# Differences of maxima made by TensorE in PSUM, and a first level of maxima in one instruction

### What is the reference?

```python
w_m = (efeat @ W_msg + b_msg).reshape(E, in_f, -1)
w_a = (efeat @ W_attn + b_attn).reshape(E, in_f, -1)
h_src = feat[src][:, :, None]
e1 = w_m * h_src
e2 = w_a * h_src
seg_max = jax.ops.segment_max(e2, dst, num_segments=N)
ex = jnp.exp(e2 - seg_max[dst])
denom = jax.ops.segment_sum(ex, dst, num_segments=N)
attn = ex / denom[dst]
ft = jax.ops.segment_sum(e1 * attn, dst, num_segments=N)
return ft.sum(axis=1)
```

### What does the change do?

The old maximum minus the new one is no longer made by VectorE in SBUF with the mask added, but by TensorE in PSUM: an identity matmul adds the old maximum and a matmul by the negated identity subtracts the new. The mask becomes a bias of ScalarE's exponential, from a new column of the metadata, and that exponential stands behind the two others of its tile. The turned edge features have one PSUM buffer where they had two, which makes room for `gap`. The first level of the maxima is one instruction of 1024 elements that waits for all eight masks, where it was two of 512.

```diff
-MW = 12
+MW = 13
...
+                    v.tensor_scalar(mask(12, 1)[:, :, 0], pairs[:, :, 0], -3 * BIG, None, ALU.mult)
...
-            gap = tsb("gap", [GP, C])
+            nident = tsb("nident", [128, 128])
...
-            pt = st.enter_context(nc.psum_tensor("pt1", [128, 2, J, 128], BF16))
+            pt = st.enter_context(nc.psum_tensor("pt1", [128, J, 128], BF16))
+            gap = st.enter_context(nc.psum_tensor("gap", [128, C], F32))
...
                     if now:
                         n, b, r = now
-                        act.wait_ge(gap_done, n + 1)
-                        act.activation(corr[:, b % 4, :], gap[:, :], ACT.Exp).then_inc(corr_done, 1)
                         for half in range(2):
                             act.wait_ge(less, 2 * n + half + 1)
                             s = work[:, b % 4, half * H:(half + 1) * H, :, 0, :]
                             act.activation(s, s, ACT.Exp).then_inc(exped, 1)
+                        act.wait_ge(gap_done, n + 1)
+                        act.activation(corr[:, b % 4, :], gap[:, :], ACT.Exp, bias=word(b, FORGET)).then_inc(corr_done, 1)
...
                     if next_but_one:
                         n, b, r = next_but_one
                         pe.wait_ge(edge_in[b % 4], 16 * (2 * r + b // 4 + 1))
-                        wait(pe, et_copied, n - 1)
+                        wait(pe, et_copied, n)
                         for i in range(J):
-                            ins = pe.transpose(pt[0:KS, b % 2, i, :], edge[:, b, i, 0:EW - 1].bitcast(BF16)[:, 0:KS], identb[:, :])
+                            ins = pe.transpose(pt[0:KS, i, :], edge[:, b, i, 0:EW - 1].bitcast(BF16)[:, 0:KS], identb[:, :])
                         ins.then_inc(turned, 1)
                     if done:
...
                         total(done, 6)
+                    if now:
+                        n, b, r = now
+                        wait(pe, corr_done, n)
+                        pe.wait_ge(chain, MS * n + 5)
+                        pe.matmul(gap[:, :], ident[:, :], state[:, (b - 1) % 4, C:2 * C], start=True, stop=False)
+                        pe.matmul(gap[:, :], nident[:, :], state[:, b % 4, 0:C], start=False, stop=True).then_inc(gap_done, 1)
                     if ahead:
                         weigh(ahead, 4)
                         weigh(ahead, 5)
...
-                    v.wait_ge(masked, J * n + G4)
-                    v.tensor_tensor(out(0, 2), s[:, 0:2], s[:, 2:4], ALU.max)
+                    by_group = s.rearrange("p (g h) i o -> p g h i o", g=2)
                     v.wait_ge(masked, J * n + J)
-                    v.tensor_tensor(out(2, 4), s[:, 4:6], s[:, 6:8], ALU.max).then_inc(chain, 1)
+                    v.tensor_tensor(out(0, 4).rearrange("p (g h) i o -> p g (h i) o", g=2),
+                                    by_group[:, :, 0:2].rearrange("p g h i o -> p g (h i) o"),
+                                    by_group[:, :, 2:4].rearrange("p g h i o -> p g (h i) o"), ALU.max).then_inc(chain, 1)
...
                     v.wait_ge(chain, MS * n + 5)
-                    wait(v, corr_done, n)
-                    v.scalar_tensor_tensor(out=gap[:, :], in0=before, scalar=word(b, FIRST_NEG),
-                                           in1=first, op0=ALU.add, op1=ALU.subtract).then_inc(gap_done, 1)
```

More of the change, by code:

```diff
@@ L1005, in gnn @@
             MS = 5
-            FIRST_NEG, SECOND_NEG, KEEP, MASKS = 1, 2, 3, 4
+            FIRST_NEG, SECOND_NEG, KEEP, MASKS, FORGET = 1, 2, 3, 4, 12
             def tile(t, q, off):
@@ L1120, in body @@
                         wait(act, w_made, J * (n - 1))
-                        act.copy(et[:, b % 2, :, :], pt[0:KS, b % 2, :, :]).then_inc(et_copied, 1)
+                        act.copy(et[:, b % 2, :, :], pt[0:KS, :, :]).then_inc(et_copied, 1)
                     if now:
                         n, b, r = now
-                        act.wait_ge(gap_done, n + 1)
-                        act.activation(corr[:, b % 4, :], gap[:, :], ACT.Exp).then_inc(corr_done, 1)
                         for half in range(2):
@@ L1171, in total @@
                                          start=False, stop=i % G4 == G4 - 1, skip_group_check=True)
-                    done, ahead, next_but_one = tile(t, q, -1), tile(t, q, 1), tile(t, q, 2)
+                    done, now, ahead, next_but_one = tile(t, q, -1), tile(t, q, 0), tile(t, q, 1), tile(t, q, 2)
                     if done:
@@ L1213, in _ @@
                 v.sem_inc(w_used, 2)
+                v.tensor_scalar(nident[:, :], ident[:, :], -1.0, None, ALU.mult)
                 v.wait_ge(primed, 1)
```

### Where does the old version spend its time?

One profiled execution on the slowest core, in us unless ns is written; L12 is line 12 of the kernel. 1 busy time (PEld: TensorE's weight loads), 2 busy tenths in 40 slices (PEclk: granted clock), 3 DMA queues, 4 the chain that ended last, 5 costly groups with the idle time before them and its releaser, 6 DMA issues. The chain is left out here.

```text
span 5530.2 us, 71295 instructions
## 1 busy us (share of the span) xinstructions
PE 4260.1 (77%) x16467; PEld 2031.9 (37%) x16615; DVE 4792.0 (87%) x7846; ACT 2991.3 (54%) x7980; POOL 4120.3 (75%) x3679
## 2 busy tenths in 40 slices
PE   2377878788887787878888888888888888888880
PEld 1244444444444444443333333333333333333330
DVE  5687778777878787869999999999999999999996
ACT  1122222222222222227878778888877788888773
POOL 6777777777777777727777777777777777777745
PEclk6699999989999999968888888888888888888885
DMA  4233333333333333202222222222222222222224
GB/s 147 70 76 77 77 77 76 78 75 78 76 76 77 78 76 77 72 18 80 80 81 82 78 78 78 78 78 78 80 82 78 78 78 78 78 78 81 81 65 121
DMA packets 350920, 434.99 MB, mean 79 GB/s; under 512 B 172480, under 2 KB 252747, under 8 KB 350509
## 3 DMA queue, kind: packets, MB, share of 16 engines
q0 software_dynamic: 128160, 187.16, 15.1%
q1 hardware_dynamic: 222605, 246.47, 14.0%
HBM read 213.99 MB, written 219.18 MB: 78 GB/s over the span
## 5 line engine op out<-in xcount | busy, mean ns | idle before, releaser
L1080 POOL DMA_INDIRECT xg<-x1tab,edge x1712 | 2038.4, 1191 | 575.2 <-issue 573.3
L1170 PE MATMUL ps<-work,ident 128*128 128x512 f32 x3424 | 1922.7, 703 | 344.0 <-DVE work L1263 255.5
L628 POOL DMA_INDIRECT bg<-btab,mt x1568 | 1692.1, 1079 | 479.2 <-issue 475.4
L829 PE MATMUL pagg<-ohh,stt 128*128 128x512 bf16 x4557 | 1666.3, 404 | 314.7 <-DVE ohh L742 314.7
L830 PE MATMUL pagg<-ohh,stt 128*128 128x270 bf16 x4704 | 1379.5, 293 | 120.7 <-DVE ohh L742 115.0
L1170 PEld LDWEIGHTS ps<-work,ident 128*128 128x128 f32 x3424 | 750.4, 232 | 1196.4 <-issue 1043.8
L1222 DVE TENSOR_TENSOR work<-pw,xg 128x1024 f32<-128x1024 f32 x856 | 912.5, 1087 | 87.3 <-PE pw L1164 51.5
L786 ACT CAST joined<-rest 128x256 bf16<-128x256 f32 x196 | 79.7, 407 | 1559.6 <-DVE rest L712 1554.0
L829 PEld LDWEIGHTS pagg<-ohh,stt 128*128 128x128 bf16 x4704 | 484.0, 103 | 1104.1 <-DVE ohh L742 492.8
L1139 ACT ACTIVATE work<-work,mt 128x256 f32<-128x256 f32 x1712 | 723.0, 504 | 1.4 <-DVE work L1222 1.3
L1107 ACT ACTIVATE work<-pw,xg 128x32 f32<-128x32 f32 x3424 | 634.2, 338 | 69.2 <-issue 52.6
(11 more groups left out here) (264 smaller groups left out, 3660.5 us busy)
## 6 DMA issues: line engine op xcount, KB each, us to landing
ssum<-state SPq DMA_DIRECT2D x214, 512.0 KB, 2.7
smax<-state SPq DMA_DIRECT2D x214, 256.0 KB, 2.9
etab<-joined SPq DMA_DIRECT2D x389, 102.0 KB
xg<-x1tab,edge POOLq DMA_INDIRECT x1712, 2.4
bg<-btab,mt POOLq DMA_INDIRECT x1568
e<-in_edge_attr_dram SPq DMA_DIRECT2D x392, 32.0 KB
e<-in_edge_attr_dram SPq DMA_DIRECT2D x392, 16.0 KB
btab<-bst SPq DMA_DIRECT2D x7, 512.0 KB, 3.9
```

The source lines that it names most:

```text
L628: g.indirect_dma_start(bg[:, h, i, :], None, btab, bass.IndirectOffsetOnAxis(ap=mt[:, h, 0, i:i + 1], axis=0)).then_inc(gathered[h], 16)
L829: pe.matmul(pagg[:, 0, :], w, ohh[:, h, i, 0:CUT], start=False, stop=False, skip_group_check=True)
L1080: g.indirect_dma_start(xg[:, b % 4, i, :], None, x1tab, bass.IndirectOffsetOnAxis(ap=edge[:, b, i, EW - 1:EW], axis=0)).then_inc(x_in[b % ...
L1170: return pe.matmul(ps[:, i // G4, :], ident[:, :], work[:, b % 4, i, :, :, :].rearrange("p i a o -> p (i a o)"), start=False, stop=i % G4 ...
```

### How long did it take before?

| what | before |
|---|---|
| time, median of 3 | 5531.24 us (5530.03 to 5533.65) |
| the profiled execution, its own time | 5531.91 us |
| its span | 5530.2 us |
| granted TensorE clock, mean | 0.869 |
| VectorE busy | 4792.0 us (87%) |
| TensorE matmul busy | 4260.1 us (77%) |
| GpSimd busy | 4120.3 us (75%) |
| ScalarE busy | 2991.3 us (54%) |
| `work` differences, 128x1024 f32 on VectorE, one | 1218 ns |
| first level of the maxima, 128x512 f32 on VectorE, one (two per tile) | 685 ns |
| totals, 128x512 f32 matmul instructions (16 per tile), one | 703 ns |

### Did it help?

The edit cost 1.0% of the run time.

The changed kernel took 5589.69 us (median of 6 executions, 5578.15 to 5596.98), the kernel before 5533.01 us (median of 6, the three told above among them); the ratio is 1.0103 with a 95% interval of 1.009 to 1.0116. It is slower by one per cent. The profiled execution took 5594.15 us, its span is 5592.4 us.

What follows compares the result with a forecast made beforehand. The prediction took a loop over TensorE, ScalarE and VectorE as the bound: 13.60 us a tile, plus 0.86 for two matmuls, less about 0.8 of low-clock cost, near 13.65 us over 214 tiles: 5535 us, range 5450 to 5700.

Steps and rivals of the forecast that it cites:

- GpSimd's slack: On GpSimd in the changed stage: its gathers leave some 0.3 us a tile, holding the time near 5460 us at best.
- the balance of TensorE: On TensorE: 0.86 us of new matmuls against about 0.8 us less low-clock cost, tile near 13.65 us, likeliest case, 5535 us.
- a loop through TensorE, ScalarE and VectorE: In the changed stage, from one tile's totals to the next: 13.60 us sets the tile's end, not VectorE alone.
- The two matmuls: On TensorE between totals and weighing: two new f32 matmuls of 256 columns, estimated at 0.43 us each, 0.86 together.
- TensorE's low clock: First part of each tile's totals runs at granted 0.50 (1.2 GHz), costing 1.7 us; about half, 0.8 us, should remain.
- the low stretch: TensorE's time at granted clock 0.50 in each tile; a denser, longer tile should move it partly off the totals.
- the clock cost: The 1.7 us a tile lost at TensorE's totals to the 1.2 GHz clock; without it the new loop needs about 12.8 us.
- the old period: Likeliest case: 214 tiles at about the tile length of before, near 13.65 us, giving 5535 us.
- the low clock on all totals: Strongest way to a slower kernel: TensorE's totals all stay slow, 0.86 us stays in each tile, 5710 us; no own chance.
- The other end that was named: If TensorE's low clock vanished, GpSimd with some 0.3 us of slack a tile would hold the time near 5460 us.

### Why was the prediction wrong on GpSimd's slack, and right on the balance of TensorE?

The main cause of the outcome: the changed kernel took 5589.69 us, 1% more than before, because GpSimd became the bound. Its nine gathers a tile were stretched by VectorE's f32 instructions with two SBUF inputs by 2.70 us a tile, where it had been 2.06, which took its 0.3 us of idle time and made the tile 13.95 us instead of 13.64. Of the growth, 0.41 us is at the maxima, joined into one instruction, and 0.34 at the differences (scores minus their maximum), which begin 0.42 us sooner behind the maxima since VectorE no longer makes the gap (old maximum minus new); at the products 0.11 us came back. With the gather of each tile's eighth edge left out, whose features are then zeros, the changed kernel took 5528.33 us against 5529.17 before; with the first level of the maxima split again it took 5532.52. Neither removes the two new matmuls.

- *The end of a tile is set by a loop through TensorE, ScalarE and VectorE, so VectorE's savings ahead of its wait for TensorE bring nothing.* Right. With the merged maxima alone in the kernel before the time was 5527.78 us, ratio 0.9997 (0.9987 to 1.0006); the 0.06 us saved from the start of the maxima to that of the differences became a longer wait for the weighing, 58.1 us in place of 44.5 from 2700 to 5300 us, which is 0.07 us a tile.
- *The two matmuls add 0.86 us to that loop.* Right in size: in the tile looked at, the first starts at 4017.64 and the weighing behind them at 4018.50 us.
- *TensorE's low clock gives about that much back.* Right, and the runs show it twice, with sizes a little off. Before, 203 of 205 totals began at a granted 0.50 (1.2 GHz); ahead of the one at 4008.15 us TensorE had worked 2.02 of 3.80 us, at 0.95. With the matmuls in and the maxima split, 127 of 204 tiles take 13.1 us and the others 13.8 to 14.8, mean 13.66, time unchanged. The first half of 141 of 205 totals takes 3.7 us there, at a clock of 1.00, and of the others 5.2 to 5.4, but for one. So the low clock costs about 1.5 us a tile, where 1.7 was said, and the loop at full clock takes 13.1 us, where 12.8 was said. When unread matmuls filled the waits in this kernel, its clock went to 1.00, its mean tile to 13.20 us and its time to 5440.67 us. The Trainium skill, in "TensorE: Matmul & The Clock Gate", section "HAM oscillation — how this bites in real kernels", tells of a loop that waits for data in each round and pays for a lowered clock each time, and advises to change the loop so that the clock stays up; here the wait is for VectorE, and the 92 us agree. Why the mixture of tiles settles so near the old 13.65 us, that the low stretch drifts off TensorE's totals in a longer tile and back in a shorter one, is argued from the tile lengths and was not isolated.
- *GpSimd has some 0.3 us of slack a tile and matters only if the clock cost vanishes.* This is the step that failed. The slack was read rightly, but it was taken as fixed. Before the change about three gathers a tile were longer than 1.4 us, at the moments of VectorE's long instructions, so GpSimd's own need depends on VectorE's program and on when its instructions fall. The change altered both: one instruction of 1.22 us stretches a gather by 1.03 where the first of two of 0.69 cost 0.50, and with the gap gone from VectorE a gather begins 0.05 us into the differences and loses 1.04 us, where it began 0.36 us into them and lost 0.70. With the maxima joined and the gap left on VectorE the gather begins 0.87 us into them and loses 0.22: the losses come to 2.00 us a tile, and that kernel took 5527.78 us. Joining two instructions was priced at a saving of about 0.1 us a tile on VectorE, and the removal of the gap at nothing; what they cost on GpSimd was left out.

The forecast was 5535 us, with the old period as the likeliest case, though the chances gave 0.39 to slower by over 0.2% and 0.37 to within it. The measured time is 55 us above the forecast, and slower. That it lies in the range of 5450 to 5700 us is owed to the width of the range and not to the account: the way to a slower kernel that was named, the low clock on all totals, was to end at 5710 us, and 127 of 201 totals run at full clock. The other end that was named, 5460 us once the clock cost vanished, needs the maxima split: filling TensorE's waits gave 5440.67 us with them split and 5627.36 us with them joined.

What stays open: which gathers meet which instruction is a matter of phase, read here from the traces. The kernel with the maxima split lost 1.70 us a tile to stretching and the one with the merged maxima alone 2.00; no run moved the differences against the gathers and nothing else.

### What carries over to other kernels?

The slack of an engine that issues gathers is not a constant: ask of each change on VectorE whether it makes longer instructions with both inputs in SBUF, or moves such an instruction to where a gather begins, and read from the timeline what a gather costs beside one. Here even taking 0.49 us of work off VectorE was part of the loss. Before counting work added to TensorE as time, look at what clock its work runs at and what it did just before; with GpSimd relieved 0.86 us a tile of new work cost nothing, and unread work in its waits brought 1.6%. When a change holds two parts that are harmless alone, price what they do to a third engine together: the joined maxima alone took 5527.78 us and the rest of the change alone 5532.52, both together 5589.69.

### What did the runs show of the hardware that was not expected?

An indirect gather on GpSimd takes 0.94 us beside VectorE instructions that read PSUM and up to 2.00 us beside a 1.22 us f32 instruction with two SBUF inputs. All 3655 gathers that began 0.05 to 0.95 us into such an instruction ended 0.81 to 0.83 us after its end. Beside two of 0.69 us, started 0.60 apart, a gather that began 0.07 us into the first took 1.44 us: it lost time to the first alone.

Twelve matmuls of 256 bf16 columns a tile, put into waits of TensorE, raised its granted clock in the stage from 0.96 to 1.00 and made the kernel 92 us faster, while in a kernel bound by GpSimd the same twelve made it 38 us slower. There 131 of 198 tiles took 13.0 to 13.2 us, where it had been 106 of 200, and the gathers lost 2.85 us a tile in place of 2.70.
